# First weights split and first four projections of a multi-head attention moved ahead of the block border, into the last turn of the experts before it

**Profiler page.** How to read it: one execution, slowest core, us unless ns; L and a number is a source line. 1 busy time by engine, 2 the same in 40 slices (tenths; PEclk the granted TensorE clock), 3 DMA queues, 4 the chain that set the end, 5 groups by cost and what they waited for, 6 DMA issues and landing times. The chain is left out here.

```text
span 1595.5 us, 26379 instructions
## 1 busy us (share of the span) xinstructions
PE 1477.4 (93%) x8888; PEld 1266.7 (79%) x8888; DVE 1213.5 (76%) x2641; ACT 847.2 (53%) x2068; POOL 625.3 (39%) x505
## 2 busy tenths in 40 slices
PE   5589999999789999996999999999999969999998
PEld 4367777777568888885799999999999857888887
DVE  6489999999885555567788888888888787555554
ACT  3468788787443332321766676666666523333232
POOL 2348777777400000002666666666666410000000
PEclk9789999999989999998999999999999989999999
DMA  2044454454510000001222222323222210001001
GB/s 97 16 96 97 105 122 105 113 122 93 133 66 21 21 21 20 0 1 40 67 62 65 66 61 67 72 55 72 55 67 60 48 33 21 21 21 40 0 1 53
DMA packets 47542, 91.52 MB, mean 57 GB/s; under 512 B 5184, under 2 KB 25664, under 8 KB 47424
## 3 DMA queue, kind: packets, MB, share of 16 engines
q1 hardware_dynamic: 47424, 90.01, 22.7%
HBM read 29.18 MB, written 2.10 MB: 20 GB/s over the span
## 5 line engine op out<-in xcount | busy, mean ns | idle before, releaser
L1678 DVE TENSOR_TENSOR f_hidden<-ps,f_silu 128x512 f32<-128x512 f32 x128 | 87.7, 690 | 201.9 <-PE ps L116 201.9
L378 POOL TENSOR_TENSOR ab_swapped<-ab_swapped,const 128x512 f32<-128x512 f32 x124 | 160.4, 1294 | 169.4 <-ACT ab_swapped L373 169.4
L1568 ACT ACTIVATE f_silu<-ps 128x512 f32<-128x512 f32 x128 | 76.3, 598 | 282.9 <-PE ps L116 282.9
L114 PE MATMUL ps<-xh,f_wl 128*128 128x512 f32 x512 | 203.2, 397 | 1.5 <-DVE f_hidden L1678 1.5
L115 PE MATMUL ps<-xl,f_wh 128*128 128x512 f32 x512 | 202.8, 396 | 0.0
L116 PE MATMUL ps<-xh,f_wh 128*128 128x512 f32 x512 | 202.6, 396 | 0.0
L1394 POOL TENSOR_TENSOR ab_qk<-ab_qk,ab_swapped 128x512 f32<-128x512 f32 x124 | 170.1, 1372 | 9.7
L73 POOL TENSOR_TENSOR rstd<-shifted,minus_half 128x4 f32<-128x4 f32 x16 | 16.5, 1034 | 366.1 <-DVE shifted L67 366.0
L1151 ACT ACTIVATE ab_probs<-ab_probs,ab_negmax 128x128 f32<-128x128 f32 (+1 forms) x256 | 114.8, 450 | 81.3 <-DVE ab_negmax L1255 79.3
L114 PE MATMUL ps<-f_wh,f_hl 128*128 128x256 f32 x512 | 144.4, 282 | 3.3 <-DVE x L1694 3.3
L115 PE MATMUL ps<-f_wl,f_hh 128*128 128x256 f32 x512 | 143.9, 281 | 0.0
(11 more groups left out here) (194 smaller groups left out, 4483.9 us busy)
## 6 DMA issues: line engine op xcount, KB each, us to landing
ab_probsT<-ab_squares SPq DMA_DIRECT2D x128, 192.0 KB, 3.6
aa_probsT<-f_stages SPq DMA_DIRECT2D x64, 256.0 KB, 4.5
b_stages<-keys SPq DMA_DIRECT2D x64, 256.0 KB, 4.7
f_stages<-wf_in SPq DMA_DIRECT2D x16, 768.0 KB, 4.4
b_stages<-wb_qkv_in SPq DMA_DIRECT2D x8, 768.0 KB, 6.1
a_stage<-wa_in SPq DMA_DIRECT2D x8, 608.0 KB, 5.7
x<-x_in SPq DMA_DIRECT2D x4, 512.0 KB, 7.1
b_stages<-wb_out_in SPq DMA_DIRECT2D x8, 256.0 KB, 3.9
```

The source lines that it names most:

```text
L114: nc.tensor.matmul(out, ll, rh, start=start, stop=False)
L378: return engine.tensor_tensor(by_batch(out), by_batch(src), table(c, rows, col), ALU.mult)
L1678: nc.vector.tensor_tensor(hidden[:, m, :], UP(m), silu[:, m, :], ALU.mult).then_inc(hid_done, 1)
```

**Starting point.**

| | before |
|---|---|
| median of three executions | 1602.23 us (1601.02 to 1603.33) |
| the profiled execution: its own time, its span | 1597.23 us, 1595.5 us |
| PE, DVE, ACT, POOL busy, share of the span | 93%, 76%, 53%, 39% |
| mean granted TensorE clock | 0.972 |

**Reference program.**

```python
x = x + attn_a(layernorm(x), ...)
x = x + ffn(layernorm(x), Wg, Wu, Wd, Wr, temperature)     # 8 experts
x = x + attn_b(layernorm(x), wq, wk, wv, wo)               # 16 heads of 128
x = x + ffn(layernorm(x), Wg, Wu, Wd, Wr, temperature)

def ffn(x, ...):
    weights = golden_weights(x, Wr, temperature)
    h = silu(x @ Wg[e]) * (x @ Wu[e])                      # for each e of 8
    return sum_e(weights[e] * (h @ Wd[e]))

def attn_b(x, wq, wk, wv, wo):
    q, k, v = rope(x @ wq), rope(x @ wk), x @ wv
    s = (q * mult) @ (k * mult).T - 1e30 * mask
    return softmax(s) @ v @ wo
```

**Patch.** The buffers and five semaphores of attention B's weights are made outside both blocks. In the last turn of the first experts, after slot 1 of the last expert, ScalarE and VectorE split attention B's first projection weights and first output weights (`first_weights_b`). Behind the last down projection, and ahead of the last turn of normed rows, TensorE makes the four projections of slot 0 into banks 0, 1, 3 and 2 (`first_projections_b`) in the experts' block. The same instructions are taken out of attention B, where the output weights had been split ahead of the main loop. The rest of attention B's order, and the second experts, stay.

```diff
--- before.py
+++ after.py
@@ -897,7 +897,48 @@
                 norm_rstd(nc, c, norm, pool, s)
 
 
-def attention_b(nc, c, name, w_qkv, w_out, stage, wo_stage, stage_in, wo_in, own_norm, norm, ahead):
+PARTS_B = [slice(0, 2), slice(2, 3)]
+
+
+def flat_b(w):
+    return w.rearrange("p a k d -> p (a k d)")
+
+
+def first_banks_b(c):
+    return [c.ps[:, bank, :] for bank in (0, 1, 3, 2)]
+
+
+def first_weights_b(nc, b):
+
+    def upper(act):
+        act.wait_ge(b.stage_in, 16)
+        for part in PARTS_B:
+            nc.scalar.copy(flat_b(b.wh[:, 0, part]), flat_b(b.stage[:, part])).then_inc(b.w_hi, 1)
+        act.wait_ge(b.wo_in, 16)
+        nc.scalar.copy(b.woh[:, 0], b.wo_stage[:]).then_inc(b.wo_hi, 1)
+
+    def lower(dve):
+        for i, part in enumerate(PARTS_B):
+            dve.wait_ge(b.w_hi, i + 1)
+            nc.vector.tensor_tensor(flat_b(b.wl[:, 0, part]), flat_b(b.stage[:, part]), flat_b(b.wh[:, 0, part]).bitcast(F32), ALU.subtract).then_inc(b.w_lo, 1)
+        dve.wait_ge(b.wo_hi, 1)
+        nc.vector.tensor_tensor(b.wol[:, 0], b.wo_stage[:], b.woh[:, 0].bitcast(F32), ALU.subtract).then_inc(b.wo_lo, 1)
+
+    return upper, lower
+
+
+def first_projections_b(nc, c, b, pe, norm):
+
+    pe.wait_ge(b.w_lo, 1)
+    pe.wait_ge(norm.lo_done, KD)
+    for i, bank in enumerate(first_banks_b(c)):
+        col = slice((i // 2) * P, (i // 2) * P + P)
+        for k in range(KD):
+            ins = matmul3(nc, bank, (b.wh[:, 0, i % 2, k, col], b.wl[:, 0, i % 2, k, col]), (c.xh[:, k, 0:G], c.xl[:, k, 0:G]), k == 0, k == KD - 1)
+        ins.then_inc(b.proj_ready, 1)
+
+
+def attention_b(nc, c, name, b, w_qkv, w_out, stage, wo_stage, stage_in, wo_in, own_norm, norm, ahead):
 
 
 
...
@@ -929,12 +969,11 @@
         S = lambda j: c.ps[:, j % 2, :]
         PROJ = lambda i: c.ps[:, 3 + i % 2, :]
         VALUES = c.ps[:, 2, :]
-        FIRST = [c.ps[:, bank, :] for bank in (3, 4, 5, 2)]
+        FIRST = first_banks_b(c)
         MIX = lambda h: c.ps[:, 5 + h, :]
         OUT = c.ps[:, 7, :]
         span = [slice(0, P), slice(P, W)]
-        flat = lambda w: w.rearrange("p a k d -> p (a k d)")
-        parts = [slice(0, 2), slice(2, 3)]
+        flat, parts = flat_b, PARTS_B
         LAST = (HP - 1, NG - 1, PAIRS - 1)
         ROPES = 4 * NG * HP
 
@@ -980,13 +1019,12 @@
 
                     pe.wait_ge(w_lo, 2 * it + 1)
 
-                if n > 0:
-                    pe.wait_ge(rope_read, 4 * n + i - 1)
-                    pe.wait_ge(swap_done, 4 * n + i - 1)
+                pe.wait_ge(rope_read, 4 * n + i - 1)
+                pe.wait_ge(swap_done, 4 * n + i - 1)
                 col = slice((i // 2) * P, (i // 2) * P + P)
                 g = slice(s * G, (s + 1) * G)
                 for k in range(KD):
-                    ins = matmul3(nc, FIRST[i] if n == 0 else PROJ(i), (wh[:, half, i % 2, k, col], wl[:, half, i % 2, k, col]), (c.xh[:, k, g], c.xl[:, k, g]), k == 0, k == KD - 1)
+                    ins = matmul3(nc, PROJ(i), (wh[:, half, i % 2, k, col], wl[:, half, i % 2, k, col]), (c.xh[:, k, g], c.xl[:, k, g]), k == 0, k == KD - 1)
                 ins.then_inc(proj_ready, 1)
 
             def project_values(it, half, s, i):
@@ -1084,8 +1122,6 @@
                     for j in range(PAIRS):
                         step(it, half, s, j)
 
-            for i in range(4):
-                project(0, 0, 0, i)
             norm_turn(nc, c, own_norm, pe, 2, own_banks)
             project(0, 0, 1, 0)
             project(0, 0, 1, 1)
@@ -1195,8 +1231,6 @@
                     for j in range(PAIRS):
                         step(it, half, s, j)
 
-            split_hi(0, 0, 0)
-            split_hi(0, 0, 1)
             norm_hi(nc, c, own_norm, act, 2, own_banks)
             swap(0, 1, 0)
             swap(0, 1, 1)
@@ -1214,7 +1248,6 @@
             exps(0, 1, 1)
             take_values(0, 0, 1)
             exps(0, 1, 2)
-            split_wo(0, 0)
             head_pair(0, 0)
             with act.Fori(0, HP // 2 - 1) as two:
                 head_pair(2 * two + 1, 1)
@@ -1322,9 +1355,7 @@
                     for j in range(PAIRS):
                         step(it, s, j)
 
-            split_lo(0, 0, 0)
             norm_stats(nc, c, own_norm, dve, 2)
-            split_lo(0, 0, 1)
             first_rope(0)
             norm_rows(nc, c, own_norm, dve, 2)
             first_rope(1)
@@ -1399,7 +1429,7 @@
                 norm_rstd(nc, c, norm, pool, s)
 
 
-def experts(nc, c, name, weights, stage, stage_in, own_norm, ahead=(), norm=None, result=None):
+def experts(nc, c, name, weights, stage, stage_in, own_norm, ahead=(), norm=None, result=None, b=None):
 
 
 
@@ -1526,6 +1556,10 @@
                         if not (last and e == 1 and s == NG - 1):
                             gate_up(*nxt)
                         down(it, e, s, first and e == 0 and s == 0)
+                        if last and e == 1 and s == 3 and b:
+
+                            pe.wait_ge(hid_done, 2 * NG * E)
+                            first_projections_b(nc, c, b, pe, norm)
                         if last and e == 1 and s in (1, 3) and norm:
                             norm_turn(nc, c, norm, pe, s // 2, norm_banks)
 
@@ -1584,6 +1618,8 @@
                         hidden_hi(it, e, s, 1)
                         if s == 1 and not (last and e == 1):
                             split_hi(*((it, 1) if e == 0 else (it + 1, 0)))
+                        if s == 1 and last and e == 1 and b:
+                            first_weights_b(nc, b)[0](act)
                         if last and e == 1 and s == 2 and norm:
                             norm_hi(nc, c, norm, act, 0, norm_banks)
 
@@ -1713,6 +1749,8 @@
                         hidden_lo(it, e, s, 1)
                         if s == 1 and not (last and e == 1):
                             split_lo(*((it, 1) if e == 0 else (it + 1, 0)))
+                        if s == 1 and last and e == 1 and b:
+                            first_weights_b(nc, b)[1](dve)
                         if last and e == 1 and s == 2 and norm:
                             norm_lo(nc, c, norm, dve, 0, norm_banks)
                         if first and e == 0 and s == 0:
@@ -1780,8 +1818,15 @@
             a.squares, a.probsT = [f_stages[:, 0:2 * PAIRS * T], a.keys[:]], b_stages[:]
             opening(nc, c, "open", a, x, const, small, temperature, order, wa, a_stage, a_in)
             attention_a(nc, c, "aa", a, wa, a_stage, a_in, norm2, [(f_stage[:, e], wf[e], f1_in[e]) for e in range(2)])
-        experts(nc, c, "f1", wf, f_stage, f1_in, norm2, ahead=[(b_stage[:], wb_qkv[0], b_in), (bo_stage[:], wb_out[0], bo_in)], norm=norm3)
-        attention_b(nc, c, "ab", wb_qkv, wb_out, b_stage, bo_stage, b_in, bo_in, norm3, norm4, [(f_stage[:, e], wf[e], f2_in[e]) for e in range(2)])
+        with ExitStack() as inner:
+            sb, sem = lambda n, s, d=F32: inner.enter_context(nc.sbuf_tensor(n, s, d)), lambda n: inner.enter_context(nc.semaphore(f"ab_{n}"))
+            b = Core()
+            b.wh, b.wl = sb("b_wh", [P, 2, 3, KD, 2 * P], F32R), sb("b_wl", [P, 2, 3, KD, 2 * P], F32R)
+            b.woh, b.wol = sb("b_woh", [P, 2, 2, D], F32R), sb("b_wol", [P, 2, 2, D], F32R)
+            b.w_hi, b.w_lo, b.wo_hi, b.wo_lo, b.proj_ready = sem("w_hi"), sem("w_lo"), sem("wo_hi"), sem("wo_lo"), sem("proj_ready")
+            b.stage, b.wo_stage, b.stage_in, b.wo_in = b_stage, bo_stage, b_in, bo_in
+            experts(nc, c, "f1", wf, f_stage, f1_in, norm2, ahead=[(b_stage[:], wb_qkv[0], b_in), (bo_stage[:], wb_out[0], bo_in)], norm=norm3, b=b)
+            attention_b(nc, c, "ab", b, wb_qkv, wb_out, b_stage, bo_stage, b_in, bo_in, norm3, norm4, [(f_stage[:, e], wf[e], f2_in[e]) for e in range(2)])
         experts(nc, c, "f2", wf, f_stage, f2_in, norm4, result=(out.rearrange("(t p) d -> p t d", p=P), stored))
```

**Estimate beforehand.** The prediction took TensorE to bound the kernel over most of its span, but VectorE at this border. Its terms of +0.2, about +0.3 and -1.3 us summed to -0.8 us, giving 1601.4 us, range 1598.3 to 1604.6 us.

**After the run.** The edit hardly moved the run time (-0.22%).

| | before | after |
|---|---|---|
| median of 16 executions each | 1602.04 us (1596.67 to 1604.32) | 1599.57 us (1595.26 to 1600.63) |
| ratio, 95% interval | | 0.9978, 0.9969 to 0.9987 |
| the profiled execution: its own time, its span | 1597.23 us, 1595.5 us | 1599.94 us, 1598.2 us |

The changed kernel is faster by 0.22% (0.13% to 0.31%), 2.5 us by the medians, 3.5 us by the ratio. The profiled execution of before was one of its quickest, so the two spans, of which the one after is longer by 2.7 us, do not show the change. They start at the turn of slot 0's normed rows in the last expert, the eight transposes of line 92 on TensorE (718.46 before, 721.65 after); the restart is TensorE's first matmul behind its wait for the third first rope (753.31 before).

A forecast was written before the change was run, and what follows sets the result against it.

The forecast's parts named there:

- all three terms of the sum of -0.8 us: Restart behind the border +0.2 us, splits in the last expert about +0.3 us, output weights' split in attention B -1.3 us.
- VectorE, not TensorE, bounds the border: At the border TensorE, the bound over most of its span, waits 2.13, 4.27 and 6.25 us, so VectorE bounds there.
- The projections delay the turn of slot 1's normed rows: Last expert: turn starts at about 736.9 instead of 733.37; norm part ending the block ends 3.5 us later, at 739.6.
- VectorE is spared 3.3 us behind the border: Behind the border, splits and waits of 2.2, 0.68 and 0.49 us go; TensorE's restart at 753.31 moves by +0.2 us.
- The splits added to VectorE in the last expert cost 0.3 us: 2.6 us of splits ahead of slot 0's norm, whose turn at 718.46 had little to spare: about +0.3 us.
- The split of the output weights is worth 1.3 us: Attention B: 1.56 us wait and 0.6 us work go; TensorE's 1.33 us wait for GpSimd largely goes: -1.3 us.
- The way to slower: Last-expert splits delay hidden rows and norm 2 to 3 us, clock returns later: about 1606.5 us; over 0.2% slower: 0.11.
- The way to faster: Border: 3.3 us spared count in full, late turn not holding it: about 1597.5 us; over 0.2% faster: 0.17.

**Why the prediction was right in its range and mis-sized in its largest term.**

The measured outcome, 0.22% faster (2.5 us by the medians, 3.5 us by the ratio), comes from the smallest part of the change: the split of the first output weights, taken from the opening of attention B. With that split moved alone the kernel took 1599.44 us against 1602.72 us, a ratio of 0.998; with all of the change but that split it took 1600.95 us, a ratio of 0.9992 whose interval holds 1. The prediction gave 1601.4 us (1598.3 to 1604.6) and held no change beyond 0.2% for the likeliest (0.72) and a faster one beyond it for unlikely (0.17); the time, 1599.57 us, lies in the range, and just beyond that bound on the faster side, so the likeliest outcome did not come. The range held because it was 6.3 us wide: all three terms of the sum of -0.8 us (+0.2, +0.3 and -1.3) erred the same way, and together they came to -3.1 us. These are the distances inside the traces from the turn of slot 0 (TensorE's transposes of that slot's normed rows in the last expert) to SyncE's third group of transfers of probabilities in attention B, 81.7 us in two traces with the order of before and 78.65 us in the changed kernel. Of the 3.1 us, 2.8 lie behind TensorE's restart (its first matmul behind the wait for the third first rope), where only this split differs: about 1.6 us are the shorter chain through the split, and 1.2 us a fall of TensorE's clock that followed its long wait in those two traces of before and not in the changed kernel's.

- VectorE, not TensorE, bounds the border: right. With the four projections put back at the start of attention B, TensorE waited 2.12 us and 1.94 us around its turn and worked at the 1.2 GHz level again, and the kernel took 1595.82 us against 1602.72 us before (0.996), less than with them moved (0.9978); its restart came 2.16 us earlier than with them moved.
- The projections delay the turn of slot 1's normed rows, and the border with it, by 3.5 us: right, 3.3 us for the turn and 3.2 us for the norm part behind it (from 14.91 to 18.23 us, and from 17.61 to 20.77 us, behind the turn of slot 0).
- VectorE is spared 3.3 us behind the border, so TensorE's restart moves by +0.2 us: right in kind. Its three parts (2.2, 0.68 and 0.49 us) add up to 3.4 us and not 3.3, and 3.4 us were spared; with a delay of 3.2 us the restart moved by -0.25 us. What the large part of the change saved it gave back. When only two projections went ahead of the turn, the delay was 0.5 us instead of 3.3, and the restart came 2.8 us earlier than in the changed kernel; that kernel took 1596.46 us against 1602.72 us before.
- The splits added to VectorE in the last expert cost 0.3 us: wrong, they cost nothing. From VectorE's last product of hidden rows of slot 1 to the turn of slot 0 it is 11.09 us before and 11.10 us after. The splits push VectorE's norm back by 2.6 us. Before, the rows were ready at 715.65, 2.8 us ahead of the turn, and after at 721.45, 0.2 us ahead of it, just as TensorE comes to turn them. So the turn had this room, which the prediction called little. VectorE before, then after:

```profile
707.37 0.69 DVE L1678 TENSOR_TENSOR f_hidden<-ps,f_silu 128x512 f32<-128x512 f32 x1 [2.11 <-PE ps L116]
...
714.27 1.38 DVE L81 TENSOR_SCALAR normed<-x,meanvar,rstd 128x256 f32<-128x256 f32 x4 [1.12 <-POOL rstd L73]
```

```profile
710.55 0.69 DVE L1714 TENSOR_TENSOR f_hidden<-ps,f_silu 128x512 f32<-128x512 f32 x1 [2.11 <-PE ps L116]
...
714.63 0.68 DVE L925 TENSOR_TENSOR b_wol<-b_stages,b_woh 128x512 fp32r<-128x512 f32 x1
...
720.07 1.38 DVE L81 TENSOR_SCALAR normed<-x,meanvar,rstd 128x256 f32<-128x256 f32 x4 [1.12 <-POOL rstd L73]
```

- The split of the output weights is worth 1.3 us, for no more than TensorE's wait of 1.33 us for GpSimd can go: this is the step that failed. The chain is ScalarE's copy, VectorE's 1.56 us of wait and 0.69 us of work (0.6 in the prediction), the ropes behind it, ScalarE's swapped rows and GpSimd's rotation. From the restart to the third group of transfers the changed kernel takes 44.05 us. The kernel before takes 45.70 us in the trace on which the term was sized, where TensorE worked at its lower level just ahead (granted clock 0.70 where the later traces have 1.00) and so used up part of the wait itself; in two more traces of the same order of work it takes 46.88 and 46.91 us. There the wait was 2.15 us, and a fall to the 1.2 GHz level behind it cost another 1.2 us. So the term was 1.7 us by the trace at hand and 2.8 us in the two later ones; with the split alone put back into the changed kernel, where no fall followed, it was 1.6 us. How often an execution of before falls either way was not measured.
- The way to slower (held-up hidden rows, a later return of the clock behind a longer idle stretch) did not come: TensorE was back at the upper level 3.3 us after the restart with the change, and also in two of three traces with the order of before. The way to faster (the 3.3 us spared count in full) was refuted by the turn that came 3.3 us late. In the two kernels that avoid the late turn, most of the 3.3 us did count: with all four projections put back the restart came 2.4 us earlier than before, with two ahead 3.0 us.

**What to carry to other kernels.**

Work moved into an engine's idle stretch is free only if nothing that others wait for is queued behind it: here 5.6 us of projections stood ahead of a 1 us turn on which the border hung, and half of them cost only 0.5 us of delay. Size a wait that a change removes by following the chain of the engine that causes it, not by the length of TensorE's wait at its end, which depends on the clock that TensorE happened to have just ahead. Where a term depends on whether TensorE's clock falls behind a wait, as it did here behind 2.15 us in two traces, one trace is not enough; take distances inside several traces rather than differences of spans.

**What the hardware showed beyond expectation.**

The same kernel took two courses in its opening. In the first trace of before TensorE ran at a granted clock of 0.70 from 776.81 to 781.81 us, waited 1.33 us and kept its clock; in the second it ran at the full clock there, waited 2.15 us and then fell, to 0.50 over a stretch of 2.5 us. The end of the wait is set by GpSimd and was the same in both (70.87 and 70.84 us behind the turn of slot 0), so being at the upper level earlier only made TensorE wait longer; the fall came behind that longer wait, and the stretch ended 1.2 us later. That the longer wait caused the fall is not shown. A wait of 2.06 us in the same place, in the kernel with the split put back, was followed by no fall:

```profile
791.50:794.00 2.50, 2.01 (x14) 1.91 (x15) 1.05 (x6) 2.42 (x5) 1.57 (x2) 1.00 0.77 210
794.00:796.50 2.50, 2.50 (x19) 2.35 (x18) 2.50 (x3) 1.57 (x5) 2.42 (x3) 1.00 0.00 0
```

Executions also differ where the change does nothing: the turn of slot 0 lay anywhere between 718.46 and 722.41 us in the eight traces. Most of that arises far ahead of it, in attention A. From the group of transfers at about 405 us to the last group there, at 423 to 426 us, it took 17.8 us in the first trace of before and 18.6 us in the kernel with all projections put back, and 20.4 to 20.6 us in the six others. Behind the third group of attention B, four traces took 796.2 to 796.5 us to the end and four 797.7 to 797.9 us; the two executions of the kernel before stand on different sides. What sends an execution one way or the other is open. Whole spans of single executions therefore say nothing by themselves on an effect of this size.
